# Local attention on TensorE: the second sequence's output on the other column half, and the output product in column halves with exchanged weights

### What is the reference?

```python
def local_attention(q, k, v):          # 8 heads of 64; window of 64 tokens
    bq = q.reshape(b, h, w, WINDOW, d) * QK_SCALE
    ...
    sim = jnp.einsum('bhwid,bhwjd->bhwij', bq, bk)
    sim = jnp.where(mask, -jnp.finfo(sim.dtype).max, sim)
    attn = jax.nn.softmax(sim, axis=-1)
    out = jnp.einsum('bhwij,bhwjd->bhwid', attn, bv)
    return out.reshape(b, h, n, d)

def _layer(x, wqkv, qs, ksc, wo, lg, lb, w1, b1, w2, b2):
    h = shift_token(x)
    q, k, v = jnp.split(h @ wqkv, 3, axis=-1)
    ...
    q = l2norm(q) * qs
    k = l2norm(k) * ksc
    q, k = rotary_xpos(q, k)
    o = local_attention(q, k, v)
    o = o.transpose(0, 2, 1, 3).reshape(b, n, INNER)
    x = x + o @ wo
    h = shift_token(x)
    ...                                # layer norm, gated MLP
    return x
```

### Which lines change?

The output of the first sequence (b = 0) stays as it was: head parity e on column half e, in bank 2. The output of the second (b = 1) goes to column half 1 - e, in bank 3. The copy to SBUF reads the first 256 columns of both banks, and OTf holds one half for each sequence. In the half of the second sequence the two heads of each pair have changed places along the partitions, so its product with the output weights uses Wox, a copy of Wo whose 64-row halves are exchanged; two more DMAs load it in each layer. The projection, four matmuls of 128 columns of weights, becomes eight of 64, one half of the array's columns for each sequence. Banks of the neighbouring products move: the projection and the transposed probabilities from 7 to 3, the transposed queries and keys from 3 and 4 to 4 and 5, the scores from 5 and 6 to 6 and 7.

```diff
+        Wox = sb("Wox", [P, FH // 2, DIM])
...
-        OTf = YTf[:, 2048:2560].rearrange("p (c n) -> p c n", n=P)
+        OTf = YTf[:, 2048:2560].rearrange("p (b c n) -> p b c n", b=2, n=SEQ)
...
-        LW, MW = 5, 11
+        LW, MW = 7, 11
...
-                sp.dma_start(Wo[:, :, :], wo[bass.ds(lay, 1)].rearrange("l (c p) o -> p (l c) o", p=P)).then_inc(s_lw, 16)
+                wol = wo[bass.ds(lay, 1)].rearrange("l (c p) o -> p (l c) o", p=P)
+                sp.dma_start(Wo[:, :, :], wol).then_inc(s_lw, 16)
+                sp.dma_start(Wox[0:64, :, :], wol[64:P]).then_inc(s_lw, 16)
+                sp.dma_start(Wox[64:P, :, :], wol[0:64]).then_inc(s_lw, 16)
...
                     j = t - 4
                     need(A["ote"], j + 1)
                     for c in range(4):
-                        last = nc.tensor.matmul(bank[7][:, 0:DIM], OTf[:, c, :], Wo[:, c, :],
-                                                start=(c == 0), stop=(c == 3))
+                        for b in range(2):
+                            r = slice(64 * b, 64 * b + 64)
+                            last = nc.tensor.matmul(bank[3][r, 0:DIM], OTf[:, b, c, :], (Wo, Wox)[b][:, c, :],
+                                                    start=(c == 0), stop=(c == 3))
                     last.then_inc(A["wo"], 1)
...
                                 v = V[r, sj, 2 * c + e, :] if b == e else VX[r, sj, c, :]
+                                g = e if b == 0 else 1 - e
                                 last = nc.tensor.matmul(
-                                    bank[2][r, c * P + 64 * b:c * P + 64 * b + 64],
+                                    bank[2 + b][64 * g:64 * g + 64, c * SEQ:(c + 1) * SEQ],
                                     v, PTf[r, c, 64 * b:64 * b + 64], start=True, stop=True)
...
-                    act.activation(OTf[:, :, :], bank[2][:, :], ACT.Copy).then_inc(A["ote"], 1)
+                    act.activation(OTf[:, :, :, :].rearrange("p b c n -> p b (c n)"), banks[:, 2:4, 0:256], ACT.Copy).then_inc(A["ote"], 1)
```

More of the change, by code:

```diff
@@ L542, in att_tile @@
                     for e in range(2):
-                        nc.tensor.matmul(bank[5 + e][:, 0:256].rearrange("p (c k) -> p c k", c=4), identb[:, :],
+                        nc.tensor.matmul(bank[6 + e][:, 0:256].rearrange("p (c k) -> p c k", c=4), identb[:, :],
                                          causal[:, None, :].to_broadcast([P, 4, SEQ]),
@@ L551, in att_tile @@
                                 last = nc.tensor.matmul(
-                                    bank[5 + e][64 * b:64 * b + 64, c * SEQ:(c + 1) * SEQ],
+                                    bank[6 + e][64 * b:64 * b + 64, c * SEQ:(c + 1) * SEQ],
                                     FT[r, c, 64 * b:64 * b + 64], FT[r, 4 + c, 64 * b:64 * b + 64],
@@ L584, in att_tile @@
                     for c in range(4):
-                        last = nc.tensor.transpose(bank[7][:, c * P:(c + 1) * P], Pf[:, q, c, :, :], ident[:, :])
+                        last = nc.tensor.transpose(bank[3][:, c * P:(c + 1) * P], Pf[:, q, c, :, :], ident[:, :])
                     last.then_inc(A["pt"], 1)
@@ L591, in att_tile @@
                     for c in range(8):
-                        last = nc.tensor.transpose(bank[3 + c // 4][:, (c % 4) * P:(c % 4 + 1) * P],
+                        last = nc.tensor.transpose(bank[4 + c // 4][:, (c % 4) * P:(c % 4 + 1) * P],
                                                    qr[q][:, c // 4, 2 * (c % 4):2 * (c % 4) + 2, :], ident[:, :])
@@ L615, in att_tile @@
                     need(A["fe"], t)
-                    nc.tensor.transpose(bank[4][:, 0:P], yc[:, q, :], ident[:, :]).then_inc(A["h"], 1)
+                    nc.tensor.transpose(bank[5][:, 0:P], yc[:, q, :], ident[:, :]).then_inc(A["h"], 1)
             def mlp_shifted(need, g):
@@ L810, in att_tile @@
                     need(A["o"], j)
-                    act.activation(PTf[:, :, :], bank[7][:, :], ACT.Copy).then_inc(A["pte"], 1)
+                    act.activation(PTf[:, :, :], bank[3][:, :], ACT.Copy).then_inc(A["pte"], 1)
                 if valid(t - 1, pairs):
@@ L815, in att_tile @@
                     need(A["s"], j)
-                    act.activation(FT[:, :, :], banks[:, 3:5, :].rearrange("p a n -> p (a n)"),
+                    act.activation(FT[:, :, :], banks[:, 4:6, :].rearrange("p a n -> p (a n)"),
                                    ACT.Copy).then_inc(A["fe"], 1)
@@ L827, in att_tile @@
                     need(A["v"], t)
-                    act.activation(hTh[:, q, :], bank[4][:, 0:P], ACT.Copy).then_inc(A["he"], 1)
+                    act.activation(hTh[:, q, :], bank[5][:, 0:P], ACT.Copy).then_inc(A["he"], 1)
                 if valid(t - 3, pairs):
@@ L1050, in att_tile @@
                     need(A["pt"], j - 1)
-                    sv = banks[:, 5:7, 0:256].rearrange("p e (c k) -> p e c k", c=4)
+                    sv = banks[:, 6:8, 0:256].rearrange("p e (c k) -> p e c k", c=4)
                     dve.tensor_reduce(fm[:, p, :, :].rearrange("p c e -> p e c"), sv, AX.X, ALU.max).then_inc(A["m"], 1)
@@ L1064, in att_tile @@
                     y = Y[:, bass.ds(t - 4, 1), :].rearrange("p o d -> p (o d)")
-                    dve.tensor_tensor(y, bank[7][:, 0:DIM], y, ALU.add).then_inc(A["res"], 1)
+                    dve.tensor_tensor(y, bank[3][:, 0:DIM], y, ALU.add).then_inc(A["res"], 1)
                 if valid(t, pairs):
@@ L1082, in att_tile @@
                     need(A["qk"], t)
-                    dve.tensor_tensor(hTl[:, q, :], bank[4][:, 0:P], hTh[:, q, :].bitcast(fp32),
+                    dve.tensor_tensor(hTl[:, q, :], bank[5][:, 0:P], hTh[:, q, :].bitcast(fp32),
                                       ALU.subtract).then_inc(A["hl"], 1)
```

### What does the profiler show before the change?

One profiled execution on the slowest core, in us unless ns is written; L12 is line 12 of the kernel. 1 busy time (PEld: TensorE's weight loads), 2 busy tenths in 40 slices (PEclk: granted clock), 3 DMA queues, 4 the chain that ended last, 5 costly groups with the idle time before them and its releaser, 6 DMA issues.

```text
span 1209.4 us, 32596 instructions
## 1 busy us (share of the span) xinstructions
PE 1124.5 (93%) x11224; PEld 984.4 (81%) x11224; DVE 1018.3 (84%) x2256; ACT 672.0 (56%) x1315; POOL 730.1 (60%) x920
## 2 busy tenths in 40 slices
PE   6899999999999999997899999979959999999797
PEld 5799999999999999995787777757747777777586
DVE  3899999999999999985888888848758888888596
ACT  2555555555555655553666666733336666666432
POOL 4455445555545555545888888831248888888234
PEclk8999999999999999998999999989989999999999
DMA  9300000000001000001111111100011111111001
GB/s 214 81 2 0 0 0 0 0 0 0 0 0 41 0 0 0 2 1 30 30 28 29 28 27 27 23 24 28 1 37 29 30 26 30 27 27 22 6 18 53
DMA packets 75045, 27.88 MB, mean 23 GB/s; under 512 B 56883, under 2 KB 72925, under 8 KB 74846
## 3 DMA queue, kind: packets, MB, share of 16 engines
q1 hardware_dynamic: 73244, 26.53, 9.7%
q10 hardware_dynamic: 1730, 0.43, 0.2%
HBM read 12.30 MB, written 2.10 MB: 12 GB/s over the span
## 4 chain that ended last, share of the span: by engine, by line
PE 70%; DVE 17%; issue 7%; ACT 2%; POOL 1%; DMA 1%; DVEq 1%; ACTq 0%; SPq 0%; POOLq 0%
PE bank L562 9%; PE bank L491 7%; PE bank L448 6%; PE bank L609 5%; PE bank L466 5%; PE bank L645 5%; PE bank L569 5%; PE bank L592 4%; PE bank L482 4%; PE bank L577 3%; PE bank L585 3%; PE bank L456 3%; PE bank L551 3%; DVE Pr L933 3%; DVE mx L930 2%
## 5 line engine op out<-in xcount | busy, mean ns | idle before, releaser
L1267 POOL TENSOR_TENSOR Pr<-Pr,rc 128x512 f32<-128x512 f32 x128 | 133.1, 1040 | 219.1 <-DVE rc L940 219.1
L737 ACT ACTIVATE PTh<-bank 128x512 fp32r<-128x512 f32 x128 | 76.4, 597 | 171.8 <-PE bank L456 171.8
L491 PE MATMUL bank<-Bm,YT 128*128 128x128 f32 x1024 | 137.5, 278 | 5.8 <-ACT YT L753 4.6
L466 PEld LDWEIGHTS bank<-KT,QP 128*128 128x128 f32 x1024 | 133.6, 191 | 10.8
L448 PE MATMUL bank<-KT,Am 128*128 128x128 f32 x1024 | 136.7, 278 | 0.5 <-ACT KT L726 0.5
L491 PEld LDWEIGHTS bank<-Bm,YT 128*128 128x128 f32 x1024 | 124.3, 192 | 13.9 <-ACT YT L753 12.5
L466 PE MATMUL bank<-KT,QP 128*128 128x128 f32 x1024 | 134.9, 275 | 0.0
L448 PEld LDWEIGHTS bank<-KT,Am 128*128 128x128 f32 x1024 | 126.0, 194 | 0.9 <-ACT KT L726 0.9
L746 ACT ACTIVATE Pr<-Pr 128x512 f32<-128x512 f32 x128 | 80.6, 629 | 47.8 <-DVE Pr L933 45.5
L795 ACT ACTIVATE Pf<-Pf 128x512 f32<-128x512 f32 x64 | 40.4, 631 | 116.1 <-DVE Pf L1054 116.1
L930 DVE TENSOR_REDUCE mx<-bank 128x4 f32<-128x512 f32 x128 | 87.8, 686 | 18.0 <-PE bank L471 13.6
(11 more groups left out here) (174 smaller groups left out, 3150.1 us busy)
## 6 DMA issues: line engine op xcount, KB each, us to landing
VX<-V SPq DMA_DIRECT2D x128, 64.0 KB, 2.2
yc<-XC SPq DMA_DIRECT2D x64, 32.0 KB
yc<-XC SPq DMA_DIRECT2D x128, 15.8 KB
XC<-in_ctx SPq DMA_DIRECT2D x1, 1664.0 KB, 20.9
XC<-in_x SPq DMA_DIRECT2D x1, 1664.0 KB, 24.1
out<-XC SPq DMA_DIRECT2D x3, 512.0 KB, 3.2
QP<-in_L_xattn_Wkv SPq DMA_DIRECT2D x1, 1024.0 KB, 7.8
XC<-in_L_ffn_wqkv SPq DMA_DIRECT2D x2, 512.0 KB, 3.8
```

The source lines that it names most:

```text
L466: nc.tensor.matmul(bank[S_BANK[uu % 2]][:, i * P:(i + 1) * P], QP[:, par, b, h:h + 2, :], KT[:, par, b, :], start=(i == 0), stop=False, sk ...
L491: last = nc.tensor.matmul(bank[OUT_BANK][:, 0:DIM], YT[:, par, h, :, :], Bm[:, h, :], start=(h == 0), stop=(h == XH - 1))
L1267: pool.tensor_tensor(Pr[:, uu, :, :], Pr[:, uu, :, :], rc[:, uu, :, None].to_broadcast([P, 4, KEYS]), ALU.mult).then_inc(s_pn, 1)
```

### What were the times without the change?

| | before |
|---|---|
| time, median of 3 runs | 1215.11 us (1211.36 to 1220.27) |
| the profiled execution's own time | 1211.18 us |
| its span in the profile | 1209.4 us |
| PE busy | 1124.5 us (93%) |
| PEld busy (weight loads) | 984.4 us (81%) |
| DVE busy | 1018.3 us (84%) |
| ACT busy | 672.0 us (56%) |
| POOL busy | 730.1 us (60%) |
| mean granted TensorE clock | 0.984 |

### What happened to the run time?

New time over old: 1.0058, so slower.

The changed kernel takes 1222.51 us (median of 20 runs, 1216.48 to 1225.47), the kernel before 1214.01 us beside it (20 runs, 1210.29 to 1222.19). The ratio is 1.0058, with a 95% interval of 1.0039 to 1.0076: slower by some 7 us by this ratio, by 8.5 us between the medians. The fastest run of the changed kernel, 1216.48 us, is still above the median before. The profiled execution took 1221.5 us.

A forecast was written before the change was run, and what follows sets the result against it. The prediction took ScalarE's copy to FT as a 1.21 us floor from the eight transposes to L616. Output product, -3 to -6 us, and projection, 0 to +4, summed to about -3 us, 1212 us; range 1198 to 1228 us.

The forecast's parts named there:

- the shorter output product would mostly become a wait for a ScalarE copy: Tile loop, transposes to L616: the copy to FT sets a 1.21 us floor, so most of 0.46 us a tile becomes waiting.
- the term of 0.89 to 0.95 us for the projection: Output projection (L569), on the path: sixteen instructions in overlapping column halves take 0.89 to 0.95 us, at most 4 us over all tiles.
- the way to a slower kernel that had been named: Projection's column halves don't overlap: 1.78 us, 0.89 us more for each of 64 tiles, about 1269 us; chance of slower 0.18.
- the 0.46 us that the scores, as many instructions over four quarters, had promised: Output product (L609): 1.08 us falls to the scores' 0.62 us, 0.46 us less TensorE a tile, 29 us over 64.
- 3 us was forecast: Output product: only tiles above the copy's floor gain, 0.21 us in one tile of four, 3 us over 64, up to 6.

### Why was the prediction wrong?

**What was predicted.** The prediction was 1212 us, 3 us less: the shorter output product would mostly become a wait for a ScalarE copy, and the output projection, cut into two column halves, would cost at most 4 us. The kernel became slower, by a ratio of 1.0058 (1.0039 to 1.0076).

**The main cause** of the slower kernel is the projection in column halves: it takes 1.02 us a tile in the chain of waits instead of 0.89, on the path of 64 tiles. With that edit alone in the kernel before, the usual turn of the tile loop rose from 7.04 to 7.18 us and the two layers, each taken from its first to its last transpose of the input, by 7.8 us. The total time of that kernel, 1221.49 us against 1218.23 of the kernel before beside it, doesn't show it by itself (ratio 0.9986 to 1.0047). In the changed kernel with the projection put back to four full matmuls, the turn was 7.04 us again, the two layers took 8.8 us less, and the time was 0.6% below the kernel before (0.9912 to 0.9967).

**The step that failed** is the term of 0.89 to 0.95 us for the projection, at most 4 us over all tiles. It measured 1.02 us, and 7.8 to 8.8 us over the two layers, so the sum changed its sign. The term was taken from the pace of the scores, where matmuls on column halves over the same rows run at once. That pace was right: the halves of the projection do overlap, and the way to a slower kernel that had been named, halves that run one after the other in 1.78 us, did not come about. What the term left out is what it takes to get into this way of working and out of it. TensorE's weight loads (PEld) and matmuls around the projection in the changed kernel, from the timeline (start us, us, engine line op out<-in, idle before):
```profile
603.48 0.39 PE L566 MATMUL bank<-Wh,hTl 128*128 128x512 f32 x1
603.79 0.13 PEld L575 LDWEIGHTS bank<-Wo,YT 128*64 128x64 f32 x1 [0.36 <-issue]
603.79 0.32 PE L575 MATMUL bank<-Wo,YT 128*64 128x128 f32 x1
603.80 0.32 PE L575 MATMUL bank<-Wox,YT 128*64 128x128 f32 x1
603.95 0.27 PE L575 MATMUL bank<-Wo,YT 128*64 128x128 f32 x1
604.06 0.27 PE L575 MATMUL bank<-Wo,YT 128*64 128x128 f32 x1
...
604.61 0.27 PE L575 MATMUL bank<-Wo,YT 128*64 128x128 f32 x1
604.82 0.19 PEld L583 LDWEIGHTS bank<-Wh,hTh 128*128 128x128 f32 x1 [0.17 <-issue]
604.82 0.50 PE L583 MATMUL bank<-Wh,hTh 128*128 128x512 f32 x1
605.15 0.40 PE L583 MATMUL bank<-Wl,hTh 128*128 128x512 f32 x1
```
and in the kernel before:
```profile
602.88 0.39 PE L562 MATMUL bank<-Wh,hTl 128*128 128x512 f32 x1
602.88 1.09 PEld L569 LDWEIGHTS bank<-Wo,YT 128*128 128x128 f32 x8
603.11 1.05 PE L569 MATMUL bank<-Wo,YT 128*128 128x128 f32 x8
603.92 0.48 PE L577 MATMUL bank<-Wh,hTh 128*128 128x512 f32 x1
604.24 0.39 PE L577 MATMUL bank<-Wl,hTh 128*128 128x512 f32 x1
```
Before, the first weights of the projection are loaded while the last matmul of queries and keys still runs (both start at 602.88), so the next matmul follows 0.23 us after that one. After, that load comes only 0.31 us later, at 603.79, together with its matmul; the second pair follows 0.16 us after the first, and the others are 0.11 us apart, the pace of single full matmuls before (0.89 us for eight). At the other end the weights of the values are loaded 0.21 us after the last pair's start, together with their first matmul. With the projection put back to full matmuls in the changed kernel, its first load starts at 604.06 again, with the last matmul of queries and keys (604.05). From the last matmul of queries and keys to the second of the values it is 1.67 us (603.48 to 605.15) instead of 1.36 (602.88 to 604.24): 0.31 us more. Of that, 0.17 us filled a wait that TensorE had before: the transposed probabilities waited for VectorE's residual, which ends 1.85 us after the start of the last matmul of queries and keys before and 1.84 us after it in the changed kernel, and their distance from that second matmul falls from 0.64 us (604.24 to 604.88) to 0.47. What is left, 0.14 us, lengthens the turn.

The Trainium skill says in "TensorEngine Tiling (Array Packing)", under Tiling Modes, Key Properties, that a change of the tiling mode, and not merely of the tile, drains TensorE. The trace agrees: the loads stop overlapping at the two borders between full matmuls and column halves, where weight loading stands idle for 0.36 and 0.17 us, and nowhere between the halves. A border that the kernel before has already looks the same: ahead of the scores, which run on 64x64 quarters behind full matmuls, weight loading stands idle for 0.21 us, and the first load and the first matmul both start at 608.04. That it is such a drain, and not another cost of the border, was not tried by a run of its own.

**What held.** The output product fell from 1.08 to 0.62 us, the 0.46 us that the scores, as many instructions over four quarters, had promised, and gave almost nothing: with the projection put back it was worth 2.7 us over both layers, where 3 us was forecast. ScalarE's copy of the transposed queries and keys is the reason. It takes 1.03 us, and the next step on TensorE starts 1.19 us after the transposes end, whatever the output product does. With only half of it copied (the queries, the keys left old), the changed kernel fell to 1199.45 us. The kernel before, with the same halved copy, fell to 1203.29 us from 1218.23 beside it, and its usual turn from 7.04 to 6.88 us. So the copy held it, too, by 0.16 us in the usual turn, more than the 0.12 us that its trace shows between the end of the output product and the next step.

**What stays open.** The two layers grew by 6.1 us in the profile, which the projection (8.8 us more, beside the shorter output product) and the shorter output product (2.7 us less) account for. The other 4 us of the profile lie mainly around the MLPs, where the granted clock was lower: 0.92 instead of 0.97 of full speed between the layers, which took 2.8 us more, and 0.96 instead of 0.99 behind the second, which took 1.7 us more. Between the layers neither part of the change shows this alone: 100.06 us at 0.97 with the projection put back, which keeps the two more weight loads, and 101.02 us at 0.98 with only the projection in halves, against 101.75 before. Behind the second layer both are slower than the kernel before as well, by 1.3 and 1.6 us. So the cause of these 4 us isn't shown. The clock also differs from run to run of the changed kernel, from a mean of 0.969 (1225.39 us) to 0.987 (1216.48 us), and whether the change lowers it in every execution wasn't settled. The kernel with the projection put back waits for the copy as well and is faster than the kernel before, so the waits for the copy are not what made the changed kernel slower.

### What carries over to other kernels?

Before a product is shortened, look at what ends last at the next step: a wait that is level with it, here a ScalarE copy of 1.02 us beside a product of 1.08, takes the gain. And when a matmul is split into column halves between full matmuls, count the way in and out, 0.31 us here, beside the pace inside; the sixteen instructions repaid nothing, as a pair of halves took the 0.11 us of one full matmul. A short stretch of TensorE that fills a wait is free until the wait is used up, so the same 0.31 us showed as 0.14 in the turn.

### What did the runs show of the hardware?

Two column halves with all 128 rows each, reading different data, run at the pace of one full matmul (0.11 us a pair for 128 columns in fp32). Four quarters took 0.62 us for 32 instructions where two took 1.08, for the output product as for the scores. The border between full matmuls and column halves cost 0.31 us for one way in and one way out, about a third of the 0.89 us that the product itself takes.
